# A vision tower in float32 on one core: row factors in two parts, slot-stage transposes ahead of the last projection, first transfers split

**Profile.** How to read it: one execution, slowest core, us unless ns; L and a number is a source line. 1 busy time by engine, 2 the same in 40 slices (tenths; PEclk the granted TensorE clock), 3 DMA queues, 4 the chain that set the end, 5 groups by cost and what they waited for, 6 DMA issues and landing times.

```text
span 1265.0 us, 32351 instructions
## 1 busy us (share of the span) xinstructions
PE 1198.8 (95%) x12430; PEld 815.0 (64%) x12430; DVE 491.6 (39%) x1682; ACT 686.6 (54%) x1226; POOL 97.1 (8%) x234
## 2 busy tenths in 40 slices
PE   6899999999999999999999999879999999899996
PEld 3576676667666766766676667666666455556764
DVE  1143324323432433243234324365788221212665
ACT  1555555545555555555555555546999432223476
POOL 0000000000000000000000000000000111110663
PEclk9899999999999999999999999975999999999998
DMA  5112112111211121121112110033451599998696
GB/s 183 40 63 82 48 48 85 58 48 49 94 48 48 61 82 48 48 84 58 48 48 95 48 48 21 11 123 110 156 176 51 230 421 420 422 422 314 196 275 201
DMA packets 50309, 161.56 MB, mean 128 GB/s; under 512 B 6006, under 2 KB 28448, under 8 KB 37984
## 3 DMA queue, kind: packets, MB, share of 16 engines
q1 hardware_dynamic: 37280, 151.41, 32.7%
q10 hardware_dynamic: 12992, 9.64, 2.5%
HBM read 138.61 MB, written 22.41 MB: 127 GB/s over the span
## 4 chain that ended last, share of the span: by engine, by line
PE 75%; ACT 9%; DMA 9%; issue 3%; DVE 2%; ACTq 1%; SPq 0%; POOL 0%; DVEq 0%; POOLq 0%
PE psum L519 13%; PE psum L446 11%; DMA slot_outputs<-arena 8%; PE psum L535 7%; PE psum L456 6%; PE psum L463 6%; ACT arena L998 4%; PE psum L467 4%; PE psum L500 4%; PE psum L550 3%; PE psum L575 3%; PE psum L753 2%; PE psum L579 2%; PE psum L505 2%; PE psum L727 2%
## 5 line engine op out<-in xcount | busy, mean ns | idle before, releaser
L826 ACT ACTIVATE arena<-psum,arena 98x784 f32<-98x784 f32 x384 | 330.2, 913 | 270.9 <-PE psum L519 270.9
L519 PE MATMUL psum<-arena 32*98 32x196 f32 x3072 | 178.0, 345 | 8.7 <-ACT arena L826 8.7
L1113 DVE TENSOR_TENSOR arena<-psum,arena 98x384 f32<-98x384 f32 x64 | 32.8, 554 | 368.7 <-PE psum L579 368.7
L519 PEld LDWEIGHTS psum<-arena 32*98 32x98 f32 x3072 | 115.1, 160 | 69.1 <-issue 59.8
L446 PE MATMUL psum<-arena 128*128 128x392 f32 x384 | 137.4, 506 | 9.8 <-DMA arena<-in_wv_lo 8.6
L446 PEld LDWEIGHTS psum<-arena 128*128 128x128 f32 x384 | 71.2, 192 | 65.5 <-issue 11.2
L535 PE MATMUL psum<-arena 98*32 98x196 f32 x2048 | 98.5, 332 | 0.0
L1097 DVE TENSOR_SCALAR arena<-psum,arena 64x392 f32<-64x392 f32 x64 | 43.5, 679 | 101.1 <-PE psum L467 100.6
L753 PE MATMUL psum<-arena 128*64 128x192 f32 x768 | 69.3, 327 | 12.7 <-issue 9.9
L535 PEld LDWEIGHTS psum<-arena 98*32 98x32 f32 x2048 | 60.3, 109 | 30.3 <-issue 16.2
L753 PEld LDWEIGHTS psum<-arena 128*64 128x64 f32 x768 | 57.2, 136 | 32.5 <-issue 28.9
(11 more groups left out here) (123 smaller groups left out, 1814.3 us busy)
## 6 DMA issues: line engine op xcount, KB each, us to landing
arena<-in_w SPq DMA_DIRECT2D x64, 1152.0 KB, 11.6
arena<-in_x SPq DMA_DIRECT2D x32, 1176.0 KB, 5.2
arena<-residual_rows SPq DMA_DIRECT2D x64, 294.0 KB
residual_rows<-arena SPq DMA_DIRECT2D x32, 294.0 KB
out<-arena ACTq DMA_DIRECT2D x32, 294.0 KB
slot_outputs<-arena SPq DMA_DIRECT2D x32, 96.0 KB, 11.0
arena<-slot_outputs SPq DMA_DIRECT2D x64, 48.0 KB, 3.9
arena<-in_wp SPq DMA_DIRECT2D x1, 576.0 KB, 6.1
```

What stands on the lines that cost most here:

```text
L519: last = mm(ps_sc[0:TP, c, t * NTOK:(t + 1) * NTOK], k_s[rows, cols(i, t)], qm[p.par][g][rows, i * NTOK:(i + 1) * NTOK], start=True, stop= ...
L826: fn(dst.rearrange("p a t n -> p a (t n)"), ps_sc[0:TP, strips, 0:TWO], ACT.Sigmoid, bias=abias, scale=float(D) ** -0.5).then_inc(sig_done, 1)
```

**Old kernel.**

| what | value |
|---|---|
| median of three runs | 1262.05 us |
| the profiled execution, its own time | 1266.83 us |
| its span in the profile | 1265.0 us |
| PE (TensorE) busy | 1198.8 us, 95% |
| ACT (ScalarE) busy | 686.6 us, 54% |
| DVE (VectorE) busy | 491.6 us, 39% |
| granted TensorE clock, mean | 0.972 |
| chain that ended last | PE 75%, ACT 9%, DMA 9%, issue 3%, DVE 2% |

**Computes.**

```python
h = patches(x) @ Wp.T + bp
q, k, v = heads(h @ Wq.T + bq), heads(h @ Wk.T + bk), heads(h @ Wv.T + bv)
o = (sigmoid(q @ k.T / sqrt(192) + bias) @ v) @ Wo.T + bo
h = layernorm(h + o)
xn = h * rsqrt(mean(h * h) + 1e-5) * norm_weight
tok = xn / max(norm(xn), 1e-5)
logits = (slots / max(norm(slots), 1e-5) * scale) @ tok.T
dispatch, combine = softmax(logits, over tokens), softmax(logits, over slots)
y = dispatch @ xn                        # per slot
y = gelu(y @ fc1 + b1) @ fc2 + b2        # each slot has weights of its own
out = layernorm(h + combine @ y)
```

**Patch.**

- The row factors are made in two parts: those of the first 29 pairs between the attention steps 30 and 31 (roots on ScalarE ahead of the last step's sigmoids, the rest on VectorE), those of the last 3 pairs during the slot stage (roots after ScalarE's step 4, the rest after VectorE's step 6). The algebra of the factors is rewritten: `rms` is now sqrt((1 + eps) var + eps^2), so three roots depend on nothing of VectorE, and six operations follow with one more for `rstd`.
- TensorE transposes the slot table within the last attention step, does the first `h_transposed` ahead of the last output projection, and goes on with the slot stage's step 1 right behind it. VectorE's moments, weighted rows and squares of the last pair lie between its first slot-stage steps.
- The dummy matmuls (`keep_busy`) are 8, 8 and 8 in the last attention step where there were 5 and 5; the 40 between the stages are gone, and steps 1 to 3 of the slot stage begin with 4, 6 and 4.
- The first pixels and embedding weights come in halves, each with its own semaphore; the value weights have theirs; the second pair's pixels are issued ahead of the constants; TensorE runs 12 matmuls on zeros and ScalarE one sigmoid on a zero before their first work.

```diff
--- before.py
+++ after.py
...
 SLOTS_AT = 4
+TABLE_OPS = 5
+EARLY = IMG2 - 3
+ROOTS_AT = 5
+RAMP = {1: 4, 2: 6, 3: 4}
 LCOEF_AT = 10
...
-def route(engine, step):
-
-    for n in range(-1, 2 * RING):
+def route(engine, step, first=-1):
+
+    for n in range(first, 2 * RING):
         step(Step(n // RING, n % RING))
...
-        emb_in, qk_in, const_in = sem("emb_in"), sem("qk_in"), sem("const_in")
+        x_half, bp_in, wv_in = [sem("x_half0"), sem("x_half1")], sem("bp_in"), sem("wv_in")
+        qk_in, const_in = sem("qk_in"), sem("const_in")
+        zero_set = sem("zero_set")
         x_in = [sem("x_in0"), sem("x_in1")]
...
-            load_x(at(0))
-            for tile, src in ((wp_s, wp), (bp_c, bp), (wv_s, wv), (wv_l, wv_lo)):
-                sp.dma_start(tile, src).then_inc(emb_in, 16)
+            for half in range(2):
+                k = slice(half * (PK // 2), (half + 1) * (PK // 2))
+                sp.dma_start(xs[0][:, k].rearrange("p k i n -> p (k i n)"),
+                             x[0, :, k].rearrange("p k i n -> p (k i n)")).then_inc(x_half[half], 16)
+                sp.dma_start(wp_s[:, k, :], wp[:, k, :]).then_inc(x_half[half], 16)
+            sp.dma_start(bp_c, bp).then_inc(bp_in, 16)
+            for tile, src in ((wv_s, wv), (wv_l, wv_lo)):
+                sp.dma_start(tile, src).then_inc(wv_in, 16)
             for tile, src in ((wqk_s, wqk), (wqk_l, wqk_lo), (bqk_c, bqk), (mask_c, masks)):
                 sp.dma_start(tile, src).then_inc(qk_in, 16)
+            load_x(at(1))
             for tile, src in consts:
                 sp.dma_start(tile, src).then_inc(const_in, 16)
-            load_x(at(1))
...
                     load_x(x_at)
-            for n in range(IMG2 - 4, IMG2):
-                store_r(at(n))
...
                         sp.wait_ge(s, p.n - RING + 1)
+                sp.wait_ge(r_out[p.par], 16 * (p.n // 2 + 1))
                 sp.dma_start(rin[p.ring].rearrange("p n d -> p (n d)"),
...
-            for s in r_out:
-                sp.wait_ge(s, 16 * (IMG2 // 2))
-            sp.wait_ge(kept, 2 * IMG2)
+            for n in range(IMG2 - 4, IMG2 - 1):
+                store_r(at(n))
             for u in range(RING):
                 load_r(ringed(0, u))
+            store_r(at(IMG2 - 1))
             for n in range(RING, NPAIR):
                 load_r(ringed(0, n))
+                if n == 6:
+                    sp.wait_ge(kept, 2 * IMG2)
                 k = n // 3 - 2
...
                         pe.wait_ge(k2_ready, p.n)
-                    pe.wait_ge(x_in[p.par], 16 * (p.half + 1))
+                    if isinstance(p.n, int) and p.n == 0:
+                        pe.wait_ge(x_half[0], 32)
+                    else:
+                        pe.wait_ge(x_in[p.par], 16 * (p.half + p.par))
+                elif isinstance(p.n, int) and p.n == 0:
+                    pe.wait_ge(x_half[1], 32)
                 for k in range(half * (PK // 2), (half + 1) * (PK // 2)):
...
+            def slots_transposed():
+                pe.wait_ge(slots_dve, SLOTS_AT)
+                for k in range(KT):
+                    last = tr(ps_g[1][0:KP, k * NS:(k + 1) * NS], slot_sq[:, k * KP:(k + 1) * KP], ident[0:NS, 0:NS])
+                last.then_inc(slT_done, 1)
+
...
                     tok_rest(ahead)
+                else:
+                    keep_busy(5, 8)
                 scores(p, 1, 0)
...
                 else:
-                    keep_busy(5, 5)
+                    keep_busy(5, 8)
                 scores(p, 1, 1)
...
                 else:
-                    keep_busy(5, 5)
+                    slots_transposed()
+                    keep_busy(7, 8)
                 scores(p, 1, 2)
...
-            pe.wait_ge(emb_in, 64)
+            pe.wait_ge(zero_set, 1)
+            for _ in range(12):
+                mm(ps_g[3][:, 0:128], zeros, zeros, start=True, stop=True)
             tok_main(at(0), 0)
...
             tok_rest(at(0))
+            pe.wait_ge(wv_in, 32)
             values(at(0))
...
             step(at(IMG2 - 1), next_too=False, second_too=False)
-            attend_main(at(IMG2 - 1), 1)
-            attend_rest(at(IMG2 - 1))
-            o_proj(at(IMG2 - 1))
-
-
-            pe.wait_ge(r_ready, NB)
-            pe.wait_ge(slots_dve, SLOTS_AT)
-            for k in range(KT):
-                last = tr(ps_g[2][0:KP, k * NS:(k + 1) * NS], slot_sq[:, k * KP:(k + 1) * KP], ident[0:NS, 0:NS])
-            last.then_inc(slT_done, 1)
-            keep_busy(5, 40)
-            pe.wait_ge(slwT_ready, 1)
-
...
             def h_transposed(p):
+                if not later(p, 1):
+                    pe.wait_ge(sig_done, 12 * IMG2)
                 for s in h1_ready:
...
                     pe.wait_ge(zs_ready, p.n)
+                else:
+                    pe.wait_ge(slwT_ready, 1)
                 for k in range(KT):
...
                     pe.wait_ge(dr_ready, p.n)
+                else:
+                    pe.wait_ge(r_ready, NB)
                 for t in range(TT):
...
             def pe_step(s):
+                if isinstance(s.i, int) and s.i == 0:
+                    keep_busy(7, RAMP.get(s.u, 0))
                 for lag, stage in ((3, weights_transposed), (1, logits), (4, y_transposed), (0, h_transposed),
...
-            route(pe, pe_step)
+            attend_main(at(IMG2 - 1), 1)
+            attend_rest(at(IMG2 - 1))
+            pe_step(Step(0, 0))
+            o_proj(at(IMG2 - 1))
+            route(pe, pe_step, 1)
...
-            act.wait_ge(emb_in, 64)
+            def roots(first, last):
+
+                c = slice(4 * first, 4 * last)
+                act.wait_ge(kept, 2 * last)
+                fn(tmp[:, c], mv[:, c, 1], ACT.Sqrt, bias=eps_c)
+                fn(rms[:, c], mv[:, c, 1], ACT.Sqrt, bias=eps2_c, scale=1.0 + EPS)
+                fn(ssu[:, c], ssu[:, c], ACT.Sqrt).then_inc(tables_act, 1)
+
+            act.wait_ge(zero_set, 1)
+            fn(idle_c, zeros[:, 0:1], ACT.Sigmoid)
+            act.wait_ge(bp_in, 16)
             h_main(at(0))
...
             step(at(0), first=True)
-            with act.Fori(0, IMG2 // 2 - 1) as i:
+            with act.Fori(0, IMG2 // 2 - 2) as i:
                 step(At(2 * i + 1, i, 1))
                 step(At(2 * i + 2, i + 1, 0))
+            step(at(IMG2 - 3))
+            step(at(IMG2 - 2))
+            act.wait_ge(slots_dve, 1)
+            fn(slot_s[:, 1:2], slot_s[:, 0:1], ACT.Sqrt)
+            roots(0, EARLY)
             step(at(IMG2 - 1), next_too=False)
-            main_out(at(IMG2 - 1))
-            rest_out(at(IMG2 - 1))
-
-
-            act.wait_ge(slots_dve, 1)
-            fn(slot_s[:, 1:2], slot_s[:, 0:1], ACT.Sqrt).then_inc(tables_act, 1)
-            act.wait_ge(kept, 2 * IMG2)
-            fn(tmp, mv[:, :, 1], ACT.Sqrt, bias=eps_c).then_inc(tables_act, 1)
-            fn(ssu, ssu, ACT.Sqrt).then_inc(tables_act, 1)
-            act.wait_ge(tables_dve, 3)
-            fn(rms, gs, ACT.Sqrt, bias=eps_c).then_inc(tables_act, 1)
-
...
-                if not later(p, 1):
-                    act.wait_ge(gs_ready, 1)
+                if isinstance(p.n, int) and p.n in (0, EARLY):
+                    act.wait_ge(gs_ready, 1 + p.n // EARLY)
                 act.wait_ge(r_in[p.ring], 16 * (p.turn + 1))
...
-            route(act, act_step)
+            act_step(Step(-1, RING - 1))
+            main_out(at(IMG2 - 1))
+            rest_out(at(IMG2 - 1))
+            for n in range(ROOTS_AT):
+                act_step(Step(n // RING, n % RING))
+            roots(EARLY, IMG2)
+            route(act, act_step, ROOTS_AT)
...
             copy = nc.gpsimd.tensor_copy
+            nc.gpsimd.memset(zeros, 0.0).then_inc(zero_set, 1)
             nc.gpsimd.memset(eps_c, EPS)
+            nc.gpsimd.memset(eps2_c, EPS * EPS)
             for two in vz:
...
             last.then_inc(vz_zero, 1)
+            nc.gpsimd.memset(ones, 1.0).then_inc(ones_set, 1)
...
-            pool.wait_ge(kept, 2 * IMG2)
-            nc.gpsimd.memset(ones, 1.0).then_inc(ones_set, 1)
             pool.wait_ge(yT_ready, NPAIR)
...
-            def finish(p):
+            def row_moments(p):
...
+
+            def weighted_rows(p):
+
...
+
+            def row_squares(p):
+
...
+
+            def finish(p):
+                row_moments(p)
+                weighted_rows(p)
+                row_squares(p)
...
             q_out(at(0))
+            v.tensor_tensor_reduce(out=slot_sq, in0=slot_rows, in1=slot_rows, scale=1.0, scalar=0.0,
+                                   op0=ALU.mult, op1=ALU.add, accum_out=slot_s[:, 0:1]).then_inc(slots_dve, 1)
             step(at(0), first=True)
...
                 step(At(2 * i + 2, i + 1, 0))
-            step(at(IMG2 - 1), next_too=False)
-
-
-            def table(ins, sem, made):
-                ins.then_inc(sem, 1)
-                dve.wait_ge(sem, made)
-
-            def rooted(n):
-                dve.wait_ge(tables_act, n)
-
```

(81 more changed lines are left out.)

**After the run.** The kernel now needs 1.3% less time.

The changed kernel took 1243.17, 1243.51, 1245.24 and 1255.23 us. Against 1259.82 to 1267.12 us for the kernel before this is a ratio of 0.9866, with a 95% interval of 0.9833 to 0.9899: about 17 us faster.

A forecast was written before the change was run, and what follows sets the result against it. TensorE was taken to set the pace, busy or on the chain through attention. Terms 12 + 14 - 3 - 3.5 + 4 = 23.5 us gave 1238.5 us with the clock up, 1250 with it down; predicted 1241 us, range 1233 to 1253.

The forecast's parts named there:

- between the stages, early roots paid: Between last projection and first transposes: early factors and reordering remove most of 13.4 us; early roots cost about 2; gain 12 us.
- slot stage at full clock: Slot stage, 848 to 890 us: 42 us would take 28 if the clock stays up, 14 us won; 6 chances in 10.
- VectorE's last pair between its first steps: Slot stage's first steps: VectorE's 4.5 us of work for the last pair now lie between them, costing about 3 us.
- late roots: Slot stage: two table loads and three roots put into ScalarE, the limit there, costing 3.5 us.
- start: Kernel's start: halves and early table load save about 5 us, late constants may take back 1 or 2; 4 us gained.
- The clock: Slot stage: clock up gives 1238.5 us; clock down about 12 us gain, 1250 us, the slower TensorE hiding part of the losses.
- The way to end slower: Clock falls during the new ramp, half for the whole slot stage: 46 us more against 16 won, about 1292 us; slower 0.02.

**Why the time fell by 17 us, and where the prediction held.**

**The main cause: the slot stage is no longer run at half clock.** In the kernel before, TensorE stood idle 2.76 us ahead of the stage's first transposes, the granted clock fell to 0.50 (1.2 GHz) and stayed there for some 50 us, in 40 of which (848 to 888 us) TensorE was busy throughout. With nothing added to the kernel before but dummy matmuls over that gap and in the stage's first steps, the clock stayed up and it took 1248.08 to 1250.89 us, where it had taken 1260.21 to 1267.99: a ratio of 0.9885 (0.9844 to 0.9926), which is 1.15 of the change's 1.34 per cent. The intervals of the two ratios overlap, so the share is a rough one. The stage, from the first to the last start of the logits, took 120.6 us instead of 137.4.

**The second cause: the work between the stages is off the chain.** Compare two kernels whose clock stays up in the stage: the changed kernel with 12 dummy matmuls in TensorE's gap behind the late roots took 1238.93 to 1244.10 us, the kernel before with its added dummies 1248.08 to 1250.89. By their ratios to the kernel before (0.9827 and 0.9885, measured on two chips, with overlapping intervals) that is about 7 us for order, split factors and start together; no run takes these apart. In the traces the first begins the logits 12.5 us earlier and needs 4.7 us more for the stage. The two causes add up to more than the change brought, because the changed kernel itself still has a spell at half clock behind its late roots.

The prediction added up five terms from a kernel at 1262 us. Term by term, on the two profiled executions (1266.83 us before, 1245.24 after, so 4 us further apart than the medians):

| term | predicted | measured |
|---|---|---|
| between the stages, early roots paid | +12 us | +13.2: from the last step's final attention group (820.8 before, 824.6 after) to the first logits, 20.75 us became 6.53, less 1.0 lost to the early roots |
| slot stage at full clock | +14 us, 6 chances in 10 | +16.8, by the kernel before with dummies alone |
| VectorE's last pair between its first steps | -3 us | -1.7 at most: 122.3 us for the stage without the late part, 120.6 in the old order |
| late roots | -3.5 us | -4.9: 127.2 us for the stage with them, 122.3 without |
| start | +4 us | -2.8; -0.5 to -1.2 in three more traces of the same start |
| sum | +23.5 us with the clock up | +20.6 at the stage's end, +21.6 in the span |

- *What bounds the kernel.* TensorE sets the pace of the attention steps, and the three places named (start, gap between the stages, clock of the slot stage) are where the traces differ most. This held.
- *Luck in the sum.* The medians moved from 1262.05 to 1244.4 us, 17.7 us, against 21 predicted. The forecast came that close because its misses have opposite signs: the two gains and VectorE's share were 5.3 us better than priced, the late roots and the start 8.2 us worse.
- *Between the stages.* The mechanism and the size held. The early roots' two table loads and four roots kept ScalarE 3.6 us, where the prediction expected about 2 us on the chain. TensorE lost 1.7 us in that step and had won 0.7 back by the end of the next, in which the kernel before has another spell at half clock (811.5 to 815.0 us) and the changed one none; so the attention groups run 2.8 us later than before in the first step and 3.8 us later in the last.
- *The clock.* The prediction made it a matter of yes (1238.5 us) or no (1250 us). The runs show two cases, both slower than priced. The clock holds through the first steps, and falls behind the late roots, where ScalarE's two table loads hold up VectorE and let TensorE stand for 2.13 us. The spell is then short (7 us in the changed kernel's trace, at 1245.24 us) or long (44 us in the trace of a variant that issues the constants ahead of the second pair's pixels, at 1255.77 us). The prediction had the slower TensorE hide part of the losses. It hid little: with that long spell the stage took 141.5 us, 4.1 more than before the change, though its spell was 7 us shorter. The changed kernel's own execution of 1255.23 us has the same granted clock as that one, 0.974 against 0.985 to 0.988 in its faster ones; that it had a long spell too is inferred, since it has no trace. With the gap behind the late roots filled no execution was over 1244.1 us, but with four executions that is no proof that the gap makes the long spell.
- *The late roots* were priced as ScalarE's time alone. 3.0 us of the 4.9 are that (the stage took 125.3 us with the gap filled, 122.3 without the late part); the other 1.9 us are put down to the clock, which this term of the sum left out.
- *The step that failed: the start.* The prediction said that splitting the first transfers and loading the table early saves 5 us, of which late constants take back 1 or 2. The first half happened: the embedding ended 4.8 us earlier. But the late constants took back more than all of it. VectorE's first addition waits for every constant; these were now issued behind 1.2 MB of pixels, and the last landed at 22.34 us, later than the 21.59 at which the addition had started before. TensorE idled 6.75 us and ran at half clock behind that, so the masked queries (VectorE's operation that the first scores need) came 3.0 us later than before. In three more traces with the same start the last constant landed at 21.50 to 21.91 us and the second attention step ran 0.5 to 1.2 us later than before instead of 2.8: the loss varies, the 4 us of gain appear in none. With the constants back ahead of the pixels the last one still landed only at 20.07 us, and the masked queries came at 26.43, as before the change (26.41): the earlier embedding won nothing up to there, as the addition waits for the last of sixteen transfers. What was left of the gain is the early table load, which put the second attention step 1.5 us ahead of the kernel before. In that trace the first transposes of the slot stage come 4.4 us earlier than in the changed kernel's; whether the time follows is open, as the faster executions of that variant (1242.96 to 1244.77 us) are no faster than the changed kernel's.
- *The way to end slower*, a clock at half for the whole stage, did not come, though the 44 us spell shows that a part of it can.

On the clock, the Trainium skill, "TensorE: Matmul & The Clock Gate", section "What's actually happening", says that the throttled state is the default and activity releases it. The traces agree in the fall after idle stretches (2.76 us ahead of the slot stage), and in that dummies hold the clock (1.00 through that stage with 28 of them added to the kernel before). They do not bear it out for the release: before the change TensorE is busy 40.00 of 40 us from 848 us on, at 0.50. The measurement decides. What ends such a spell no run here isolates.

On the late roots, the Trainium skill, "ScalarE: Activation LUTs", section "What ACT_TABLE_LOAD costs", puts a load at about 1283 ns. The trace agrees with 1.28 us. The page adds a drain of about 1380 ns to each switch. The trace does not show it, and the measurement decides: the activation ahead of the load ends at 847.71 us, the load runs from 847.73 to 849.01, and the root behind it starts at 849.02.

**What to carry to other kernels.**

Read the granted clock beside the busy share before pricing a gap: here 2.76 us of idle TensorE were followed by some 50 us at half clock, which cost 17 us, six times their length, and 28 dummy matmuls won most of what a deep reordering did. After a reordering, look for the next gap of that kind on the same engine: an operation moved into a tight pipeline (here two table loads on the limiting engine) costs its own time and can leave such a gap (here 2.13 us, with 7 to 44 us at half clock behind it). And when first transfers are put in another order, find the last transfer that each engine's first operation waits for; splitting those ahead of it gains nothing if that one moves back.

**What the runs showed of the hardware.**

- How long a spell at half clock in the slot stage lasted varied widely: 51 us in the kernel before, 44 us with the constants ahead of the pixels, 17 us without the dummies in steps 1 to 3, 7 us in the changed kernel. In all four TensorE was busy for nearly all of it.
- The clock fell after waits of 2.76 us (kernel before, at 839 us), of 2.13 us with shorter ones around it (changed kernel) and of 1.93 us (kernel before, in the last attention step, for 3.5 us); it did not fall after the wait of 1.60 us behind the early roots.
- The small constants took long to be usable: the last of the sixteen was issued at 15.06 us and released VectorE at 22.34, 7.3 us later (6.7 to 7.4 us in three more traces), and 6.2 us later (13.92 to 20.07) with the 1.2 MB of pixels behind them instead of ahead.
